# A fused attention and mixture-of-experts kernel: a new order for the dense stretch and its seam, and another ending

## The edit

- GpSimd: the last four of the first group's five root computations (`LATE`, batches 1 to 4) come after the last indirect write. In the dense stretch a batch's last two scatters come one period later, behind the next batch's root. The exponential of the routing weights is made by GpSimd for the last two batches.
- The dense order of TensorE, ScalarE and VectorE is rewritten; the last periods have an order of their own. The first four token tiles are loaded before the last batch's copy, and the identity matmuls at the seam are gone.
- Twelve result buffers in place of eight; the four new ones lie in a tile that is dead by then. The finishing of the first group starts two tiles later.
- Tail: TensorE no longer adds the results; VectorE does. Batch 5's statistics go to ScalarE, as sums with `accum_out`. Batches 1 to 4 are normalised in the tail, and their stores wait until every load has landed.

```diff
-    XR, YR = 16, 8
+    XR, YR = 16, 12
-        PERIODS = B + 2
-        LAST_AT = GT[0] + 7
-        WARM = 30
+        PERIODS = B + 3
+        LAST_AT = GT[0] + 9
+        AHEAD = 4
+        LATE = GROUPS[0][-4:]
...
+            for j in range(AHEAD):
+                load_tile(j)
+            second_copy(B - 1)
+            for j in range(AHEAD, NT):
...
-            for b in GROUPS[0][:-2]:
+            for b in range(LATE[0]):
                 store_out(b)
             results_landed(NT)
...
+            sp.wait_ge(batch_loaded[B - 1], 16 + 16 * K)
+            for i, b in enumerate(LATE):
+                if i < 2:
+                    sp.wait_ge(half_ready, C * (i + 1))
+                else:
+                    sp.wait_ge(out_ready, C * (LATE[0] + i - 1))
+                sp.dma_start(out_view[b], out_sb[:, b, :, :]).then_inc(out_stored, 16)
...
+            def gap_power(a):
+                pool.wait_ge(gap_done, a + 1)
+                pool.wait_ge(wgt_done, a - 1)
+                pool.tensor_tensor(gap_exp[a % 2][:, :], euler[:, :], gap[a % 2][:, :], ALU.pow).then_inc(gap_exp_done, 1)
...
+                if ok(i - 3):
+                    scatter(i - 3, C - 1)
                 if ok(i - 2):
-                    for c in range(C):
+                    for c in range(C - 1):
                         scatter(i - 2, c)
...
-                if step == 3:
+                if step == 3 and b not in LATE:
                     norm3(b)
-            for b in GROUPS[1]:
+            for b in LATE:
                 norm3(b)
+            for n, b in enumerate((FIRST + 1, FIRST, FIRST + 2)):
+                inverse_root(rstd3[:, b, :], vareps3[:, b, :], ve3_done, FIRST + 1 + n, rstd3_done)
...
-            for b in GROUPS[1]:
-                if b == FIRST:
-                    half_sum(b)
-                    whole_sum(b)
-                else:
-                    whole_sum_pe(b)
-                last_stats(b)
...
+            half_sum(F, columns=H1)
+            whole_sum(F, n=F + 1, columns=H1)
+            dve.wait_ge(rest_loaded, 16 * K)
+            half_sum(F, columns=H2)
+            whole_sum(F, n=F + 2, columns=H2)
+            half_sum(F + 1)
+            whole_sum(F + 1, n=F + 3)
...
+                last = act.activation(out_sb[:, FIRST, c, :], base[:, FIRST * C + c, :], ACT.Square,
+                                      bias=neg_mean[:, c:c + 1], accum_out=square_sum[:, c:c + 1])
...
-                if i == B:
-                    pe.wait_ge(mix_copied, B)
-                    keep_clock(6, pA)
...
-            pe.wait_ge(ysb_done, NT)
-            for _ in range(WARM):
-                pe.matmul(banks[7][:, 0:P], ident[:, :], ident[:, :], start=True, stop=True)
-            for b in GROUPS[1][1:]:
-                pe.wait_ge(batch_loaded[b], 16 + 16 * K)
-                for k in range(K):
-                    last = pe.matmul(banks[b - FIRST][:, :].rearrange("p (c d) -> p c d", c=C), ident[:, :], y_in[k][:, b, :, :],
-                                     start=k == 0, stop=k == K - 1)
-                last.then_inc(part_done, 1)
```

More of the change, by code:

```diff
@@ L148, in build @@
         hT = [sb(f"hT{i}", [P, H]) for i in range(3)]
-        ysb = [sb(f"ysb{i}", [P, D]) for i in range(YR)]
+        ysb = [sb(f"ysb{i}", [P, D]) for i in range(YR - C)] + [expT[:, c * D:(c + 1) * D] for c in range(C)]
         y_in = [rows[k][:, :, 0:D].rearrange("p (b c) d -> p b c d", b=B) for k in range(K)]
@@ L297, in store_out, with second_copy @@
                 sp.dma_start(out_view[b], out_sb[:, b, :, :]).then_inc(out_stored, 16)
-            for a in range(B):
+            def second_copy(a):
                 sp.wait_ge(x1_done, C * (a + 1))
@@ L304, in _, with load_tile @@
                 sp.dma_start(rows[1][:, g, 0:D], rows[0][:, g, 0:D]).then_inc(twin_done[a % 2], 16)
-                if a == GROUPS[0][-1] + 2:
+            first_rows = {}
+            def load_tile(j):
+                q, n = place(j)
+                if n % PACK == 0:
+                    _, first_rows[q] = nc.values_load_multi_w_load_instructions(
+                        table[q][1:2, n:min(n + PACK, GT[q])], engines=[SP], min_val=0, max_val=E * CAP[q] + (SPARE - 1) * P,
+                        skip_runtime_bounds_check_because="a region's start and a tile's number in it, both made here")
+                if j >= XR:
+                    sp.wait_ge(y_stored[(j - XR) % YR], 16 * ((j - XR) // YR + 1))
+                sp.dma_start(xin[j % XR][:, :], xs_dram[q][bass.ds(first_rows[q][n % PACK], P), :])\
+                    .then_inc(xin_loaded[j // 2 % (XR // 2)], 16)
+            for a in range(B - 1):
+                second_copy(a)
+                if a == GROUPS[0][-1] + 1:
                     store_pads(0)
             rows_landed(0)
-            for j in range(NT):
-                q, n = place(j)
+            for j in range(AHEAD):
+                load_tile(j)
+            second_copy(B - 1)
+            for j in range(AHEAD, NT):
                 if j == XR:
@@ L326, in _ @@
                     load_results(j - GT[0] - XR)
-            for b in GROUPS[0][:-2]:
+            for b in range(LATE[0]):
                 store_out(b)
             results_landed(NT)
-            for b in GROUPS[1]:
+            sp.dma_start(y_in[0][:, FIRST, H1, :], ys_view[0, FIRST][:, H1, :]).then_inc(batch_loaded[FIRST], 16)
+            sp.dma_start(y_in[0][:, FIRST, H2, :], ys_view[0, FIRST][:, H2, :]).then_inc(rest_loaded, 16)
+            for b in range(FIRST + 1, B):
                 load_results(b)
[L333 to L340, removed]
+            sp.wait_ge(batch_loaded[B - 1], 16 + 16 * K)
[5 more added lines that the diff above has]
+                sp.dma_start(out_view[b], out_sb[:, b, :, :]).then_inc(out_stored, 16)
+            made = C * (LATE[0] + 3)
+            sp.wait_ge(out_ready, made)
+            sp.dma_start(out_view[FIRST + 1], out_sb[:, FIRST + 1, :, :]).then_inc(out_stored, 16)
+            for n, b in enumerate((FIRST, B - 1)):
+                sp.wait_ge(out_ready, made + (n + 1) * C // 2)
+                sp.dma_start(out_view[b][:, H1, :], out_sb[:, b, H1, :]).then_inc(out_stored, 16)
+                sp.wait_ge(half_ready, 2 * C + (n + 1) * C // 2)
+                sp.dma_start(out_view[b][:, H2, :], out_sb[:, b, H2, :]).then_inc(out_stored, 16)
+            sp.wait_ge(out_stored, 16 * (B + 2))
         @block.gpsimd
@@ L411, in _ @@
                     norm1(7)
+                if i - 2 == B - 2:
+                    gap_power(i - 2)
+                if ok(i - 3):
+                    scatter(i - 3, C - 1)
                 if ok(i - 2):
-                    for c in range(C):
+                    for c in range(C - 1):
+                        if i - 2 == B - 2 and c == C - 2:
+                            gap_power(i - 1)
                         scatter(i - 2, c)
@@ L483, in _ @@
             for i in range(PERIODS):
[L484 to L487, removed]
+                if ok(i - 3):
+                    if i - 3 < B - 2:
+                        silu(i - 3, 1)
+                if 1 <= i <= E:
+                    split_weights(i - 2 if i > 1 else SH)
+                if i == E:
+                    split_weights(E - 1)
                 if ok(i):
                     norm_out(i)
-                if ok(i - 2):
+                    exps(i)
+                    copy(prob[:, :], pA[:, :], expT_done, i + 1, prob_done)
+                if i - 2 == B - 2:
+                    silu(i - 2, 1)
                     silu(i - 2, 0)
-                if ok(i):
-                    exps(i)
-                if ok(i - 2):
+                if i - 2 == B - 1:
+                    silu(i - 2, 1)
+                    xt_high(0)
+                    silu(i - 2, 0)
+                if ok(i - 2) and i - 2 < B - 2:
                     gap_power(i - 2)
@@ L498, in _ @@
                 if ok(i):
-                    copy(prob[:, :], pA[:, :], expT_done, i + 1, prob_done)
+                    copy(av[:, :], pA[:, 0:P], av_done, i + 1, av_copied)
                 if ok(i - 1):
                     x1_high(i - 1)
[L502 to L507, removed]
+                if ok(i - 2) and i - 2 < B - 2:
+                    silu(i - 2, 0)
                 if ok(i):
@@ L534, in _ @@
                 b, c = last_step(j, 8)
-                if b is not None:
+                if b is not None and b not in LATE:
                     last_norm(b, c)
@@ L540, in _ @@
                 act.wait_ge(y_stored[i], 16 * len(range(i, NT, YR)))
-            for b in GROUPS[1]:
+            act.dma_start(y_in[1][:, FIRST, H1, :], ys_view[1, FIRST][:, H1, :]).then_inc(batch_loaded[FIRST], 16)
+            act.dma_start(y_in[1][:, FIRST, H2, :], ys_view[1, FIRST][:, H2, :]).then_inc(rest_loaded, 16)
+            for b in range(FIRST + 1, B):
                 act.dma_start(y_in[1][:, b, :, :], ys_view[1, b]).then_inc(batch_loaded[b], 16)
-            for b in GROUPS[1]:
```

(195 more changed lines are left out.)

106 lines of the change are left out of this document (48 added, 58 removed).

## The program it belongs to

```python
# attention part, x: (8, 512, 128), 4 heads of 32
xn = (x - mean) / jnp.sqrt(var + EPS) * gamma + beta
q, k, v = jnp.split(jnp.einsum('bnc,ck->bnk', xn, w_qkv), 3, axis=2)   # then split into heads
q = q * DIM_HEAD ** (-0.5)
k = jax.nn.softmax(k, axis=1)                       # over the tokens
context = jnp.einsum('bnhd,bnhe->bhde', k, v)
out = jnp.einsum('bhde,bnhd->bnhe', context, q)     # then heads joined
attn = jnp.einsum('bnk,kc->bnc', out, w_out) + b_out + x
x = layernorm(x + attn)
# mixture of experts: E = 8 experts, hidden 256, top 2, and one shared expert
probs = jax.nn.softmax(jnp.einsum('td,ed->te', xf, w_router), axis=-1)
topw, topi = jax.lax.top_k(probs, 2)
topw = topw / jnp.sum(topw, axis=-1, keepdims=True)
comb = jnp.sum(topw[..., None] * jax.nn.one_hot(topi, E), axis=1)
shared = (silu(xf @ sg.T) * (xf @ su.T)) @ sd.T
h1 = jax.nn.silu(jnp.einsum('td,ehd->teh', xf, Wg))
h2 = jnp.einsum('td,ehd->teh', xf, Wu)
routed = jnp.einsum('te,ted->td', comb, jnp.einsum('teh,edh->ted', h1 * h2, Wd))
x = layernorm(x + routed + shared)
```

## The kernel as it stood

| | |
|---|---|
| time, median of 3 runs (lowest to highest) | 279.64 us (279.26 to 279.86) |
| time of the profiled execution | 280.09 us |
| its span | 278.4 us |
| busy, share of the span | TensorE (PE) 87%, VectorE (DVE) 67%, GpSimd (POOL) 61%, ScalarE (ACT) 56% |
| TensorE busy from 80 to 90 us | 9.21 us |
| VectorE, ScalarE, GpSimd busy from 80 to 90 us | 7.02, 6.31, 7.74 us |
| TensorE busy from 160 to 200 us | 40.00 us |
| TensorE busy from 261 to 278 us | 6.67 us, at a mean granted clock of 0.60 |

### One profiled run, no edit

The page is one execution under the profiler, slowest core; times in us unless marked ns, Lnnn a source line. Parts: engine busy times, 40 slices in busy tenths (PEclk is TensorE's granted clock), DMA queues, the critical chain, the costliest instruction groups (busy, mean ns, idle before and its releaser), DMA issues.

```text
span 278.4 us, 6283 instructions
## 1 busy us (share of the span) xinstructions
PE 241.9 (87%) x1558; PEld 201.6 (72%) x1558; DVE 185.9 (67%) x786; ACT 157.1 (56%) x365; POOL 171.0 (61%) x212
## 2 busy tenths in 40 slices
PE   7787989999999999887999999999997999978440
PEld 7565667867677777655899999999995999867210
DVE  3968796887777886846665665566556999830460
ACT  2316676675758586645665666666564577750041
POOL 3532157876867667676777776666655788873120
PEclk9979999999999999999999999999999999999675
DMA  6995011212121213375333333333227934211912
GB/s 185 345 382 101 20 48 61 66 49 69 59 66 50 76 39 108 92 182 132 105 88 100 96 101 88 81 93 93 68 75 228 265 100 124 87 34 37 267 38 75
DMA packets 42658, 30.43 MB, mean 109 GB/s; under 512 B 4824, under 2 KB 39262, under 8 KB 42624
## 3 DMA queue, kind: packets, MB, share of 16 engines
q1 hardware_dynamic: 36496, 20.77, 27.4%
q0 software_dynamic: 4544, 8.47, 9.3%
q10 hardware_dynamic: 1584, 0.79, 1.1%
HBM read 15.35 MB, written 13.47 MB: 104 GB/s over the span
## 4 chain that ended last, share of the span: by engine, by line
PE 22%; issue 12%; POOL 11%; DMA 6%; DVE 2%; ACT 2%; SPq 1%; POOLq 1%; ACTq 0%; DVEq 0%
POOL ys_dram L422 10%; PE bank L1232 6%; DMA rows<-ys_dram 4%; PE bank L1140 3%; PE bank L1141 3%; PE bank L1142 3%; PE bank L1221 3%; DMA ys_dram<-ysb,xin 2%; PE bank L1119 2%; PE bank L1260 1%; POOL rstd L354 1%; DMA xin<-xs_dram 1%; PE bank L1104 1%; ACT rows L461 1%; DVE ysb L867 1%
## 5 line engine op out<-in xcount | busy, mean ns | idle before, releaser
L422 POOL DMA_INDIRECT ys_dram<-ysb,xin x78 | 77.5, 993 | 33.1 <-issue 26.9
L370 POOL DMA_INDIRECT xs_dram<-rows,pos x64 | 65.2, 1019 | 29.1 <-issue 17.8
L861 DVE TENSOR_TENSOR hid_r<-bank,silu_r 128x256 f32<-128x256 f32 x78 | 32.9, 422 | 33.9 <-ACT silu_r L515 33.5
L1232 PEld LDWEIGHTS bank<-w_raw,hT 128*128 128x128 f32 x312 | 46.6, 190 | 8.1 <-issue 1.4
L1232 PE MATMUL bank<-w_raw,hT 128*128 x312 | 47.5, 274 | 1.0 <-DVE ysb L867 1.0
L354 POOL TENSOR_TENSOR rstd<-vareps,neg_half 128x4 f32<-128x4 f32 x24 | 24.7, 1032 | 37.0 <-DVE vareps L567 17.2
L515 ACT ACTIVATE silu_r<-bank 128x256 f32<-128x256 f32 x78 | 29.8, 382 | 17.8 <-PE bank L1142 17.8
L446 ACT ACTIVATE hT<-bank 128x256 f32<-128x256 f32 x78 | 29.9, 384 | 15.4 <-PE bank L1221 15.1
L1140 PE MATMUL bank<-w_hi,xt_hi 128*128 x78 | 37.5, 480 | 1.0 <-DVE xt_lo L756 0.8
L1221 PE MATMUL bank<-ident,hid_r 128*128 128x128 f32 x156 | 29.9, 274 | 1.8 <-DVE hid_r L861 1.8
L1141 PE MATMUL bank<-w_hi,xt_lo 128*128 x78 | 30.8, 395 | 0.0
(11 more groups left out here) (162 smaller groups left out, 488.5 us busy)
## 6 DMA issues: line engine op xcount, KB each, us to landing
xin<-xs_dram SPq DMA_DIRECT2D x78, 65.0 KB, 1.9
w_raw<-experts_in SPq DMA_DIRECT2D x9, 384.0 KB, 7.0
rows<-ys_dram SPq DMA_DIRECT2D x13, 256.0 KB, 4.6
x_all<-x_in SPq DMA_DIRECT2D x8, 256.0 KB, 5.3
rows<-rows SPq DMA_DIRECT2D x8, 256.0 KB, 2.7
out<-x_all SPq DMA_DIRECT2D x7, 256.0 KB
ys_dram<-ysb,xin POOLq DMA_INDIRECT x78, 2.3
xs_dram<-pad_rows SPq DMA_DIRECT2D x16, 65.0 KB
```

Of the source, the lines that this page charges most:

```text
L370: pool.indirect_dma_start(xs_dram[group_of(a)][:, :], bass.IndirectOffsetOnAxis(pos[a % 2][:, c, k:k + 1], 0), rows[k][:, g, :], None).the ...
L422: pool.indirect_dma_start(ys_dram[:, :], bass.IndirectOffsetOnAxis(xin[j % XR][:, IDX:IDX + 1].bitcast(U32), 0), ysb[j % YR][:, :], None, ...
L861: dve.tensor_tensor(hid_r[j % 2][:, :], r_gu[j % 3][:, H:GU], silu_r[j % 2][:, :], ALU.mult).then_inc(rhid_done, 1)
L1232: last = pe.matmul(r_y[j % 2][:, 0:D], hT[j % 3][:, h * P:(h + 1) * P], wd, start=h == 0, stop=h == HH - 1)
```

## A guess before measuring

TensorE's busy share was taken to bound the dense period, and TensorE to pace the routed stretch. Gains 3.5 + 1 + 1.5 + 1 + 3 = 10 us gave 269.6, set to 270.5 us for overlap, range 266 to 276.

## Measured

Run time went down by 6.3%.

The changed kernel took 262.5 us (median of 4 runs, 260.46 to 262.97) beside 279.75 us for the kernel before (median of 4, 279.26 to 279.95): the ratio is 0.937, 95% interval 0.932 to 0.942. It is 17.2 us faster. The forecast was 270.5 us with 266 to 276 as the range, so the direction held and the range did not.

What follows compares the result with a forecast made beforehand.

Steps and rivals of the forecast that it cites:

- Filling GpSimd's wait: Dense stretch, GpSimd: two scatters of the batch before, put behind the root, fill its 1.63 us wait for positions.
- The step that failed: Dense stretch: TensorE's busy share keeps the period above 11.7 us; half that bound, 0.5 us in about seven periods, 3.5 us.
- The seam: Change-over from dense to routed stretch: loading the first token tiles before the last copy gives about 1 us.
- The stand in the routed stretch: Routed stretch: TensorE once stood for the first group's late results; using them two tiles later returns about 1.5 us.
- The late roots: Near the routed stretch's end: four 1.07 us roots go behind the last write and twelve result buffers loosen the ring, 1 us.
- The tail: After the last write: without TensorE's identity matmuls root and bias end 3.5 us sooner, less 0.5 for held stores: 3 net.
- The discount: Whole kernel: some stretches hide each other, so the summed 269.6 us becomes 270.5.
- The slower case: Dense order exposes 1 us waits in eight periods, held stores cost 4 us, against tail's 3: about 282 us; slower 0.11.

## Afterwards

### Why the direction was right and the size too small

**The main cause.** The dense stretch gave 7.7 of the 17.3 us of span, and it took two parts of the change together. Two loops ran through the dense stretch before, of nearly the same length. One was GpSimd's: root, wait for VectorE's positions, eight scatters, 13.15 us in most periods. The other ran through TensorE, ScalarE and VectorE in their old order, 12.6 us; it shows once the first is shortened. With two of the eight scatters put behind the next root and nothing else changed, the kernel took 276.15 us beside 279.12, at 12.64 us a period. With everything changed except those scatters it took 278.11 us, at 13.5 to 13.9 us a period: VectorE's new order made the positions later, 2.67 us behind the root, and so lengthened GpSimd's loop. With both it took 262.5 us, at 11.1 to 11.2 us in three of five periods. The five dense periods say it most plainly: the scatters alone took 1.7 us off them, the rest of the change alone added 3.1, and both together took off 7.7. In the time the two ratios alone, 0.989 and 0.996, multiply to 0.986, and together they measured 0.937.

**Filling GpSimd's wait.** The prediction said that scatters behind the root fill the wait for positions. That was right for the changed kernel, where GpSimd runs from root to root without a wait for data. But it is not enough: with the scatters moved and nothing else, GpSimd waited 0.4 to 1.6 us in each period for the variance that the root needs. In the changed kernel a further 1.0 us operation in each of GpSimd's periods made the period 1.0 to 1.1 us longer and the kernel 4.5 us slower, at 267.04 us. So GpSimd's own queue is now the floor. How short the other loop has become was not measured, only that it is no longer than that.

**The step that failed.** The prediction took TensorE's busy share as a floor: busy 9.21 of 10 us, so the period could not fall below 92% of 12.7, or 11.7 us, and half of that bound, 0.5 us a period, was expected: 3.5 us. The period fell to 11.1, and the dense stretch gave 7.7 us. TensorE's new order stood in the forecast only as a risk of new waits and was given no gain of its own; but without the new order the moved scatters took only 1.7 us off the stretch. Which engine's new order it takes, TensorE's, ScalarE's or VectorE's, was not tried one by one. The risk was real: with the scatters in their old place TensorE stood idle for about 2.1 us a period, in wait for VectorE.

TensorE's busy time was no floor. For nearly the same products, at full clock, it was 12.21 us a period in the kernel before, 11.78 with the old order and only GpSimd's scatters moved, and 11.05 with the new order. So a part of what was read as work was the pace of the other engines. The rows give a reading of it, which no run tested by itself: in a row of router products of 0.26 us each, the next begins 0.11 to 0.12 us later, while a product with a pause behind it counts its whole length. A busy time read in one kernel is no bound for the next. The page "Perfetto Trace Analysis" of the Trainium skill, in its section "Identifying the Most-Contended Engine", says that matmul busy share is not a good measure of how close a kernel is to the roofline, and takes the share of peak FLOP/s and the busy share of weight loads in its place. For the weight loads the trace agrees: they were busy 9.44 of 13.15 us before, 72%, and 9.28 of 11.19 us after, 83%, while the products showed 93% already before. The period was also taken from one of two shorter pairs of roots, 12.7 us; the other three were 13.15 to 13.34.

**The seam.** This is the change-over from the dense to the routed stretch, where the first token tiles are now loaded before the last copy. Forecast 1 us, measured 1.8 us from the last root to tile 2. The mechanism was not tested by itself. It hangs on the dense stretch: with the scatters in their old place it was 3.5 us longer. There TensorE ran no product for 2.9 us around its start, and its granted clock was at the lower level for the next 10.2 us or so.

**The stand in the routed stretch.** Before, TensorE paused at tiles 57 and 58 because the first group's results landed after VectorE wanted them. The prediction said that using them two tiles later returns 1.5 us. Right in mechanism: with the finishing two tiles earlier again, a stand of 1.7 us came back at tiles 57 and 58. Between the two traces those tiles gained 2.5 us; a smaller loss at tile 15, 0.5 us, whose cause was not looked for, is part of why the stretch as a whole gained 2.3.

**The late roots.** Four root computations of GpSimd came behind its last write. Forecast 1 us together with the twelve result buffers, measured 2.0 us from tile 77's first product to the last write's landing. With the four roots back between the writes the last write started 2.8 us later and the kernel took 264.87 us. An indirect write costs GpSimd 1.28 us from start to start and a tile costs TensorE about 1.48, so in the four tiles from one root to the next it can regain 0.8 us, less than the 1.07 us of the root. Near the end nothing is left to hide that. What the buffers gave was not tried by itself.

**The tail.** Forecast 3 us net, measured 1.8. VectorE without TensorE's identity products was indeed quicker: from the landing of the results that it waited for to the last bias it was 7.2 us (246.63 to 253.81), where it had been 10.1 us (260.92 to 271.04) with 3.8 us of TensorE's products in between. What the forecast missed is the load. It started the sums at 258.7, where batch 5 was there, and gave the landing of batch 6 no term. These results landed 7.4 us after the last write, in place of 6.1. With batch 5 loaded whole and not in halves it was 6.4, and the tail was 20.9 us, 2.7 less than before. The held stores cost nothing that can be seen: from the end of the last store's issue to the end of the span was 5.3 us, where it had been 5.7.

**The discount.** The prediction took 0.9 us off because some stretches might hide each other. They follow one another, and their savings added up to the whole span. By the spans, of the 8 us between forecast and result, 4.2 come from the dense stretch, 0.9 from this discount and 1.8 from the fill, which varies from trace to trace; the seam, the stand and the roots gave 2.6 more than forecast and the tail 1.2 less.

**The slower case.** Its three terms, 8 us of waits and 4 of stores against 3 in the tail, add up to 289 us; the 282 stated comes out only with the other forecast gains, 7 us, counted in as well.

### What to carry to other kernels

When several engines run one software pipeline in program order, list every loop with its length before pricing a change. Where two are nearly as long, breaking one alone shows almost nothing, and a change to the other can even lose; try both together before giving either up. Do not read headroom from busy shares: a GpSimd queue that was full showed as 79% busy (8.80 of 11.19 us), and TensorE, at 93% of a period of 13.15 us, was busy 1.2 us less once the period was 11.19. Add up the queue's own steps from start to start, and test a suspected floor by adding one operation of known length.

### What the runs showed of the hardware that was not expected

- GpSimd's eight indirect scatters start 1.26 us apart, of which 0.96 us is recorded as busy and 0.30 as issue. The Trainium skill, in the section "Identifying the Most-Contended Engine" of "Perfetto Trace Analysis", takes occupancy as a fair measure for GpSimd. Here it was 79% with the queue full, so the measurement decides: the gaps have to be counted.
- TensorE's busy time for nearly the same 81 products went from 12.21 us to 11.78 when only GpSimd's scatters moved, and to 11.05 with the new order as well, at full clock in all three.
- One 256 KB result tensor loaded as two pieces in place of one, on each of two queues and at the head of six loads, put the landing of the next batch off by 1.0 us (7.1 to 7.9 us after the last write in five traces, against 6.1 to 6.4 in three).
- TensorE busy 10.41 of 13.50 us, with no product from 116.39 to 119.29, was followed by 10.2 us at the lower granted clock (0.61 over 13.1 us); in the changed kernel, busy 11.26 of 11.40 us before the seam, it stayed at 1.00.
